# Softmax denominators of a Perceiver attention, summed and inverted with queries on the partitions

### What is the reference?

```python
qn = rmsnorm(q, q_gamma) * SCALE
kn = rmsnorm(k, k_gamma)
sim = jnp.einsum('bhid,bhjd->bhij', qn, kn)
sim = jnp.where(full_mask[:, None, None, :], sim, neg)
attn = jax.nn.softmax(sim.astype(jnp.float32), axis=-1).astype(sim.dtype)
out = jnp.einsum('bhij,bhjd->bhid', attn, v)
out = out.transpose(0, 2, 1, 3).reshape(b, nl, INNER)
return out @ W_out + b_out
```

### What was edited?

The denominators are computed with queries on the partitions: the exponentials (or psums) are the weights of a matmul, 128 keys x 128 queries, and one column of ones moves. For each of 4 query tiles and 2 heads this leaves one column, eight in a bank. VectorE inverts the 128x8 values into rec. A new function, spread, brings them back to the layout of acc_psum: column c of rec, broadcast to 64 columns, is the weight, and the identity moves. ScalarE copies the result to rden. The functions are called at other places of the loops, and the last pair is no longer inverted in two halves.

```diff
--- before.py
+++ after.py
@@ -230,7 +230,7 @@
         qsq = nc.alloc_sbuf_tensor_at("qsq", [P, TB, D], F32, offset=probs_at + (NPROB - 1) * 2 * S * 4)
         psums = place(at, "psums", [P, 2, 2 * S])
         rden = place(at, "rden", [P, S])
-        den = place(at, "den", [P, S])
+        rec = place(at, "rec", [P, 2, TB * 2])
         attnT = place(at, "attnT", [P, NPAIR, S])
         ctx_in = place(at, "ctx_in", [P, 2, TB, D])
 
@@ -626,16 +626,31 @@
                 weigh(b, p, j + 1)
 
             def denominators(b, p):
+
                 m = b * NPAIR + p
                 bank = ring.take(pe, ("den", b, p))
-                for j in range(SUMMED_DVE[p], KT0):
+                pe.wait_ge(psums_added, sums_added(b, p, SUMMED_DVE[p] - 1))
+                for t in range(TB):
                     for h in range(2):
-                        pe.matmul(bank[h * DH0:(h + 1) * DH0, :], ones[:, 0:DH0], probs[:, step(b, p, j) % NPROB, h, :],
-                                  start=(j == SUMMED_DVE[p]), stop=False, skip_group_check=True)
-                pe.wait_ge(psums_added, sums_added(b, p, SUMMED_DVE[p] - 1))
-                for h in range(2):
-                    last = pe.matmul(bank[h * DH0:(h + 1) * DH0, :], ones[:, 0:DH0], psums[:, m % 2, h * S:(h + 1) * S],
-                                     start=(SUMMED_DVE[p] == KT0), stop=True, skip_group_check=True)
+                        c = 2 * t + h
+                        for j in range(SUMMED_DVE[p], KT0):
+                            pe.matmul(bank[:, c:c + 1], probs[:, step(b, p, j) % NPROB, h, t * P:(t + 1) * P], ones[:, 0:1],
+                                      start=(j == SUMMED_DVE[p]), stop=False)
+                        last = pe.matmul(bank[:, c:c + 1], psums[:, m % 2, h * S + t * P:h * S + (t + 1) * P], ones[:, 0:1],
+                                         start=(SUMMED_DVE[p] == KT0), stop=True)
+                last.then_inc(unit_done, 1)
+
+            def spread(b, p):
+
+                m = b * NPAIR + p
+                ring.wait_evacuated(pe, ("den", b, p))
+                bank = ring.take(pe, ("rd", b, p))
+                for t in range(TB):
+                    for h in range(2):
+                        c = 2 * t + h
+                        last = pe.matmul(bank[h * DH0:(h + 1) * DH0, t * P:(t + 1) * P],
+                                         rec[:, m % 2, c:c + 1].broadcast_to([P, DH0]), ident[:, :],
+                                         start=True, stop=True, skip_group_check=True)
                 last.then_inc(unit_done, 1)
 
             def out_projection(b):
@@ -679,9 +694,10 @@
                     last = pe.matmul(bank[:, n:n + E], ones16[:, :], earlier[:, NT, :], start=True, stop=True)
                 last.then_inc(unit_done, 1)
 
-            def shared_up(b):
-
-                for part, name in enumerate(("sg", "su")):
+            def shared_up(b, names=("sg", "su")):
+
+                for name in names:
+                    part = int(name == "su")
                     bank = ring.take(pe, (name, b))
                     for k in range(KC):
                         last = pe.matmul(bank, sh_gu[:, k, part * M0:(part + 1) * M0], hT[:, k, b * S:(b + 1) * S],
@@ -730,15 +746,20 @@
                             router(b - 1)
                         if j == 2 and p == 1:
                             denominators(b, 0)
+                        if j == 6 and p == 1:
+                            spread(b, 0)
                         if j == 10 and p == 1 and b:
                             ranks(b - 1)
                 weigh_two(b, 1, KT0 - 2)
                 denominators(b, 1)
                 if b + 1 < B:
                     transposes(g + 4)
+                    spread(b, 1)
                     project_keys(g + 3)
                 else:
-                    shared_up(0)
+                    shared_up(0, ("sg",))
+                    spread(b, 1)
+                    shared_up(0, ("su",))
                 out_projection(b)
             ring.grow()
             shared_down(0)
@@ -1314,12 +1335,12 @@
                 else:
                     ring.wait_done(act, ("den", b, p))
 
-            def take_denominators(b, p):
+            def take_inverses(b, p):
 
                 m = b * NPAIR + p
                 if m:
                     act.wait_ge(attn_evacuated, m)
-                copies(("den", b, p), den[:, :])
+                copies(("rd", b, p), rden[:, :])
 
             def exps(b, p, j):
                 n = step(b, p, j)
@@ -1377,12 +1398,13 @@
                             expert_norm_turned(b - 1)
                         if j == 9 and p == 0 and b:
                             router_exp(b - 1)
-                        if j == 3 and p == 1:
-                            take_denominators(b, 0)
+                        if j == 7 and p == 1:
+                            take_inverses(b, 0)
                 if b + 1 < B:
-                    take_denominators(b, 1)
                     evac_turned(g + 4)
+                    take_inverses(b, 1)
                     keys(g + 3)
+            take_inverses(B - 1, 1)
             shared_silu(0)
             shared_silu(1)
             expert_norm_turned(B - 1)
@@ -1743,29 +1765,25 @@
                 else:
                     dve.tensor_tensor(dst, dst, src, ALU.add).then_inc(psums_added, 1)
 
+            def invert_sums(b, p):
+
+                key, m = ("den", b, p), b * NPAIR + p
+                if m >= 2:
+                    ring.wait_done(dve, ("rd",) + divmod(m - 2, NPAIR))
+                ring.wait_done(dve, key)
+                dve.reciprocal(rec[:, m % 2, :], ring.bank(key)[:, 0:TB * 2]).then_inc(ring.evacuated(key), 1)
+
             def normalize_attention(b, p):
-                key, m = ("den", b, p), b * NPAIR + p
-                if m:
-                    dve.wait_ge(attn_evacuated, m)
-                if m == B * NPAIR - 1:
-                    ring.wait_done(dve, key)
-                    dve.wait_ge(pv_done, KT0 * (m + 1))
-                    for i in range(2):
-                        half = slice(i * S // 2, (i + 1) * S // 2)
-                        ins = dve.reciprocal(rden[:, half], ring.bank(key)[:, half])
-                        if i == 0:
-                            link(ins)
-                        else:
-                            ins.then_inc(ring.evacuated(key), 1)
-                            ring.wait_evacuated(dve, key)
-                        dve.tensor_tensor(attnT[:, p, half], acc_psum[:, m % 2, half], rden[:, half], ALU.mult).then_inc(attn_evacuated, 1)
-                    return
-                ring.wait_evacuated(dve, key)
-                link(dve.reciprocal(rden[:, :], den[:, :]))
+
+                m = b * NPAIR + p
+                ring.wait_evacuated(dve, ("rd", b, p))
                 dve.wait_ge(pv_done, KT0 * (m + 1))
                 if b and p == 0:
                     ring.wait_done(dve, ("wo", b - 1, 1))
-                dve.tensor_tensor(attnT[:, p, :], acc_psum[:, m % 2, :], rden[:, :], ALU.mult).then_inc(attn_evacuated, 1)
+                n = 2 if m == B * NPAIR - 1 else 1
+                for i in range(n):
+                    part = slice(i * S // n, (i + 1) * S // n)
+                    dve.tensor_tensor(attnT[:, p, part], acc_psum[:, m % 2, part], rden[:, part], ALU.mult).then_inc(attn_evacuated, 1)
 
             def add_attention(b):
                 dve.wait_ge(bias_added, b + 1)
@@ -1896,14 +1914,18 @@
                         if j == 10 and p == 0 and b + 1 < B:
                             normalize(g + 4)
                         if j == 4 and p == 1:
+                            invert_sums(b, 0)
+                        if j == 8 and p == 1:
                             normalize_attention(b, 0)
-                        if j == 6 and p == 1 and b:
+                        if j == 5 and p == 1 and b:
                             choose(b - 1)
                         if j == 11 and p == 1 and b:
                             place_choices(b - 1)
+                invert_sums(b, 1)
+                if b + 1 < B:
+                    evac_turned(g + 4)
                 normalize_attention(b, 1)
                 if b + 1 < B:
-                    evac_turned(g + 4)
                     key_low(g + 3)
                 else:
                     shared_multiply(0)
```

### What does the profiler show before the change?

The page is one execution under the profiler, slowest core; times in us unless marked ns, Lnnn a source line. Parts: engine busy times, 40 slices in busy tenths (PEclk is TensorE's granted clock), DMA queues, the critical chain, the costliest instruction groups (busy, mean ns, idle before and its releaser), DMA issues.

```text
span 942.1 us, 12961 instructions
## 1 busy us (share of the span) xinstructions
PE 790.8 (84%) x4098; PEld 545.3 (58%) x4098; DVE 688.7 (73%) x1883; ACT 438.9 (47%) x843; POOL 301.4 (32%) x319
## 2 busy tenths in 40 slices
PE   4999999899989999789985798899955419999990
PEld 2654674376437644477762565666734407888870
DVE  5879778887887678854546665768679976777866
ACT  2378257536743573223332426363523206777750
POOL 2000010021010001365526670424241563766730
PEclk9999999999999999989997999999978558999995
DMA  8000000000000000759976310000000501755618
GB/s 265 24 1 23 23 1 23 23 23 1 23 1 1 23 1 1 290 147 292 291 155 221 104 34 0 1 23 1 23 0 0 223 20 50 253 178 200 222 54 276
DMA packets 47794, 82.88 MB, mean 88 GB/s; under 512 B 5648, under 2 KB 36368, under 8 KB 47472
## 3 DMA queue, kind: packets, MB, share of 16 engines
q1 hardware_dynamic: 39664, 60.15, 18.6%
q0 software_dynamic: 7632, 20.85, 7.6%
q10 hardware_dynamic: 432, 1.05, 0.3%
HBM read 60.14 MB, written 21.89 MB: 87 GB/s over the span
## 4 chain that ended last, share of the span: by engine, by line
PE 57%; DVE 20%; ACT 9%; issue 7%; POOL 4%; DMA 3%; SPq 0%; DVEq 0%; ACTq 0%; POOLq 0%
PE acc_psum L616 8%; PE ring_psum L604 6%; PE ring_psum L572 5%; PE ring_psum L557 4%; PE ring_psum L982 3%; PE ring_psum L844 2%; PE ring_psum L782 2%; PE ring_psum L584 2%; PE ring_psum L1004 2%; PE ring_psum L794 2%; PE acc_psum L782 2%; PE ring_psum L863 2%; ACT h_parts L1612 2%; ACT h L1610 1%; DVE prod L2128 1%
## 5 line engine op out<-in xcount | busy, mean ns | idle before, releaser
L1744 DVE TENSOR_TENSOR psums<-psums,probs 128x1024 f32<-128x1024 f32 x80 | 97.9, 1224 | 17.8 <-ACT probs L1334 10.7
L1334 ACT ACTIVATE probs<-ring_psum,mbias,rkey 128x512 f32<-128x512 f32 x128 | 89.7, 778 | 31.9 <-issue 11.3
L616 PE MATMUL acc_psum<-probs,vals 128*64 128x512 f32 x384 | 96.3, 611 | 2.4 <-ACT probs L1334 2.4
L1158 POOL TENSOR_SCALAR rowhot<-iota,rrow 128x128 f16<-128x128 f32 x32 | 22.6, 724 | 194.8 <-DVE rtile L1835 194.8
L1246 POOL DMA_INDIRECT y_choices<-y,y_to x40 | 42.3, 1056 | 47.2 <-DVE y L2323 38.0
L1174 POOL DMA_INDIRECT xg<-h_rows,source x47 | 44.5, 946 | 36.3 <-PE ring_psum L774 32.2
L616 PEld LDWEIGHTS acc_psum<-probs,vals 128*64 128x64 f32 x384 | 24.0, 136 | 48.4 <-issue 41.9
L1334 ACT ACTIVATE probs<-ring_psum,lbias,rkey 128x512 f32<-128x512 f32 x64 | 44.4, 781 | 15.9 <-PE ring_psum L604 13.1
L982 PE MATMUL ring_psum<-eT_parts,w_parts 128*128 128x320 f32 x288 | 48.5, 324 | 3.6 <-issue 2.3
L1233 POOL DMA_INDIRECT xg<-l_rows,source x40 | 46.7, 1166 | 14.9 <-issue 9.4
L844 PE MATMUL ring_psum<-ctx_t,uT 128*128 128x512 f32 x100 | 47.8, 616 | 2.8 <-ACT uT L1412 1.6
(11 more groups left out here) (401 smaller groups left out, 1987.8 us busy)
## 6 DMA issues: line engine op xcount, KB each, us to landing
w<-in_w SPq DMA_DIRECT2D x32, 512.0 KB, 6.4
y_rows<-ysb SPq DMA_DIRECT2D x47, 128.0 KB, 4.1
ctx_in<-in_ctx SPq DMA_DIRECT2D x8, 512.0 KB, 3.9
e_gu<-in_e_gu SPq DMA_DIRECT2D x1, 4096.0 KB, 13.8
ctx_t<-in_ctxT SPq DMA_DIRECT2D x8, 512.0 KB, 5.5
ctx_n<-in_ctx SPq DMA_DIRECT2D x8, 512.0 KB, 5.6
y_choices<-zeros SPq DMA_DIRECT2D x1, 4096.0 KB, 16.8
y_both<-y_choices SPq DMA_DIRECT2D x16, 256.0 KB, 6.0
```

The costliest lines, as they stand in the source:

```text
L616: last = pe.matmul(acc_psum[h * DH0:(h + 1) * DH0, m % 2, :], vals[:, j, (2 * p + h) * DH0:(2 * p + h + 1) * DH0], probs[:, n % NPROB, h, ...
L1334: act.activation(probs[:, n % NPROB, h, :], ring.bank(key), ACT.Exp, bias=lbias[:, :] if j < TB else mbias[:, b, j - TB:j - TB + 1], scale ...
L1744: dve.tensor_tensor(dst, dst, src, ALU.add).then_inc(psums_added, 1)
```

### What were the times without the change?

| what | value |
|---|---|
| median of 3 runs | 949.56 us (949.34 to 950.16) |
| the profiled execution: time | 943.81 us |
| the profiled execution: span | 942.1 us |
| TensorE matmul busy | 790.8 us (84%) |
| VectorE busy | 688.7 us (73%) |
| ScalarE busy | 438.9 us (47%) |
| reciprocals of 128x512 (L1764) | 7, 23.4 us |
| mean granted TensorE clock | 0.935 |

### Faster or slower?

Run time went up by 2.8%.

| | before | after |
|---|---|---|
| median | 949.45 us (948.49 to 950.16, 4 runs) | 975.00 us (973.55 to 981.42, 4 runs) |
| ratio, 95% interval | | 1.0283 (1.0234 to 1.0331) |
| profiled execution: time, span | 943.81, 942.1 us | 973.61, 971.9 us |
| mean granted TensorE clock | 0.935 | 0.919 |
| start of the first routing matmul behind the attention (tilehot) | 401.48 us | 431.17 us |

The kernel is 25.6 us slower. The last row places the loss: in the two traces the routing matmul starts 29.7 us later and the span is 29.8 us longer, so practically everything happens before it, in and just behind the attention.

A forecast was written before the change was run, and what follows sets the result against it. TensorE was taken to bound the attention stage, nearly without a break except in later batches' second pairs. 20 us more TensorE work plus 2 of new wait less 10 given back made 12 us slower: 961 us, range 955 to 967.

The forecast's parts named there:

- the nearest row: L584, two moving columns: 1.68 us for 16 instructions, 0.105 each, used to price the one-column denominator matmuls.
- spreading: Attention, each pair: 16 more TensorE instructions over 128 columns, at most 1.7 us, about 1.2 with half-width weights.
- 20 us more TensorE work: Attention: one-column denominators and spreading add 0.6 + 2.0 + 2.4 = 5 us of TensorE per batch, 20 in all.
- a new wait: First pair's bank, freed by VectorE behind the add of step 4, delays step 6's scores: 0.5 us per batch, 2 in all.
- 10 us given back: Three later batches: missing reciprocal and earlier choice return 2.6 us idle before the pair's end, 0.6 behind; about 10 in all.
- the second pair's sums: Second pair of each batch: 48 one-column instructions take 5.0 us in place of about 3.0.
- the first pair's: First pair of each batch: 16 one-column instructions take 1.7 us in place of 1.08.
- The way to the other side: One-column matmuls and spreading two abreast, about 0.055 us: added work some 8 us, ending at 947; faster by over 0.2%: 0.09.

### Why was the prediction right about the direction and wrong about the size?

**The main cause.** The change is 25.6 us slower (949.45 to 975.00 us). About half of it or a little more, 12.5 to 15.2 us, is TensorE's clock: at the end of each batch's second pair, 48 instructions in a row load 128x128 weights and move one column each, and while they run the granted clock falls from 1.00 to 0.50 (2.4 to 1.2 GHz), for 10 us in the first batch and about 7 in each other one. With 64 moving columns in place of one, the same number and order of instructions and the same weight loads, the clock stays at 1.00 there and the kernel takes 959.78 us. That is 15.2 us less by the two medians and by the start of the next stage in the two traces, and 12.5 less with each kernel taken against the kernel before of its own set of runs. The rest, 13.1 us by that set, is what the change costs without the fall. The Trainium skill says (TensorE: Matmul & The Clock Gate, Part 1: The HAM clock gate) that a monitor of the engine's activity switches between 1.2 and 2.4 GHz. The traces agree with the two levels, with the matmul row of the profile busy 10.00 of 10 us while the clock was at 0.50.

**The step that failed.** The prediction priced the 48 instructions from the nearest row, 16 two-column matmuls in 1.68 us, and multiplied by three: 5.0 us. The price of one was right (0.112 us at full clock), but the row came from a stretch of 1.7 us, and three such stretches in a row are not three times one. In the trace the clock fell 2.4 to 4.7 us after the start of the stretch; the 48 took 8.2, 7.2, 7.1 and 6.0 us in the four batches, and what stands behind them, transposes, spreading and projections, ran at half clock too. The sum had no term for the clock.

**The work at full clock: right, a little small.** Forecast were 20 us more TensorE work, 2 us for a new wait and 10 us given back, 12 us in all. The kernel with the 64 columns is the change without the fall, and it is 13.1 us slower than the kernel before in the same set of runs (946.70 to 959.78). Its terms by the trace: 5.4 us for the second pair's sums where the kernel before has 2.6, as this part of its chain of waits shows (start us, us, what),

```profile
95.53 1.72 PE ring_psum L633 x8
97.25 0.88 PE ring_psum L637 x4
```

so 2.8 more where 2.0 was forecast; the first pair's 1.85 us where 1.08 stood; spreading 1.0 us a pair where 1.2 was forecast. That is 2.8 + 0.8 + 2.0 = 5.6 us per batch, 22 in all. Less the 8.9 us of waits that are gone (below), and with 2.8 us of the new wait, that makes some 16 us; the two traces are 14.5 us apart at the first matmul of the next stage (401.48 and 415.96 us), so the account closes to some 2 us. (Each of the two traces also has a short dip of the clock worth 1.7 us: with the change at 33 to 37 us, ahead of all changed code, and before at 273 to 277 us, behind two of the waits that are gone.) The Trainium skill (TensorE: Matmul & The Clock Gate, LDWEIGHTS) has a weight load take its number of columns over 1.2 in ns, so 107 ns for 128; at full clock the traces agree, with 112 ns from one instruction to the next for one column as for 64. At a granted clock of 0.50 the one-column ones stood 213 ns apart.

**What was given back: right, within about 1 us.** Before, TensorE waited 4.8 us for the routing choice, 1.7 us for the last normalization and 2.4 us for exponentials behind the choice, 8.9 in all where 10 were forecast; VectorE had a reciprocal of 3.35 us to do for each pair. After, with reciprocals of 0.2 us and the choice taken one step earlier, none of these waits is in the trace, and a stretch of the second pair in the second batch is busy 16.00 of 16 us. Which of the two moves gave back how much is open, as no run has one without the other. The new wait for the bank that VectorE frees came too, 2.1 us in all (2 forecast). With only 16 one-column instructions at the end of each second pair, and the last two key tiles left out of the sum, the kernel took 944.16 us against 947.56. That is not yet a gain for the method: the part left out takes the kernel before 6.9 us.

**The way to the other side** (one-column matmuls and spreading two abreast, at 0.055 us each) did not come: the one-column instructions stood 0.112 us apart. The spreading came near it, 16 instructions in 1.0 us or 0.064 each, but had been forecast at 0.075, so little was left to win.

### What carries over to other kernels?

A matmul instruction that moved one column took the 0.112 us that one with 64 columns took, and a long row of them also cost the clock, for itself and for the dense work behind it; look at the granted clock in windows of one or two microseconds where such a row stands, before believing a price taken from a short one. Where the weight load sets the pace, try more moving columns: here 64 in place of one took no longer, kept the clock and gave 12.5 to 15.2 us back. Swapping the operands to shrink a VectorE instruction has to be weighed against the instructions that it adds to TensorE: in this f32 form 12 instructions over 512 columns took 2.6 us and the 48 that replaced them 5.4, even at full clock.

### What did the hardware show unexpectedly?

- The clock fell with TensorE busy throughout: 10.00 of 10 us busy at a granted clock of 0.50. It did so in each of four batches of the change, and in three of four batches of the kernel before with 48 one-column instructions added; in the remaining one the clock had fallen behind a wait and stayed at 0.50 through the whole row of 10.4 us.
- Stretches of 16 one-column instructions (1.9 us) mostly left the clock alone: of the four in the changed kernel one was followed by a fall of about 3.4 us (within 180 to 184 us), of the eight in the kernel that has only such stretches none. A fall of the same size stands in the kernel before without any such instruction, so the cause of that one is open.
- Two 512-column instructions behind each twelve of one column did not keep the clock up in three batches of four; in the first batch the stretch at 0.50 grew to about 14 us, and that kernel took 988.44 us. What in the last batch kept it at 1.00 is not settled.
